# A per-expert output bias in a mixture-of-experts stage: loaded to one partition and multiplied in by TensorE, or loaded to all partitions and added by VectorE

## The diff under test

`b2` of the step's expert is loaded to each of the 125 partitions, 1 KB each, in place of one partition. TensorE's fifth product of the down layer is left out, and the fourth closes the accumulation. VectorE adds the bias to the PSUM result into a new SBUF tile `ready` and waits for that addition before it multiplies by the mask and adds to `y`. SyncE refills a buffer when that addition is done, where it waited for the down layer before.

```diff
-        b1, b2 = sb("b1", [128, WRING, HC]), sb("b2", [1, WRING, D])
+        b1, b2 = sb("b1", [128, WRING, HC]), sb("b2", [P, WRING, D])
...
-        mask = sb("row_mask", [P, 2, 1])
+        mask, ready = sb("row_mask", [P, 2, 1]), sb("rows_biased", [P, 2, D])
+        biased = c.sem("rows_biased")
...
                     if known(s, WRING):
-                        sp.wait_ge(down, s - WRING + 1)
+                        sp.wait_ge(biased, s - WRING + 1)
...
-                    sp.dma_start(b2[:, b, :], c.b2[ds(e, 1)]).then_inc(loaded[b], 16)
+                    sp.dma_start(b2[:, b, :], c.b2[ds(e, 1)].rearrange("a d -> (a d)").partition_broadcast(P)).then_inc(loaded[b], 16)
...
                     for m in range(HC):
-                        pe.matmul(c.ps[4 + b % 2][0:P, 0:D], h[:, b % 2, m, :], w2[:, b, m, :], start=(m == 0), stop=False)
-                    pe.matmul(c.ps[4 + b % 2][0:P, 0:D], c.ones[0:1, 0:P], b2[:, b, :], start=False,
-                              stop=True).then_inc(down, 1)
+                        mm = pe.matmul(c.ps[4 + b % 2][0:P, 0:D], h[:, b % 2, m, :], w2[:, b, m, :], start=(m == 0),
+                                       stop=(m == HC - 1))
+                    mm.then_inc(down, 1)
...
                     v.wait_ge(down, s + 1)
+                    v.tensor_tensor(ready[:, b % 2, :], c.ps[4 + b % 2][0:P, 0:D], b2[:, b, :], ALU.add).then_inc(biased, 1)
+                    v.wait_ge(biased, s + 1)
                     to = y[:, ds(j, 1), :]
-                    v.scalar_tensor_tensor(out=to, in0=c.ps[4 + b % 2][0:P, 0:D].unsqueeze(1), scalar=mask[:, b % 2, :],
+                    v.scalar_tensor_tensor(out=to, in0=ready[:, b % 2, :].unsqueeze(1), scalar=mask[:, b % 2, :],
                                            in1=to, op0=ALU.mult, op1=ALU.add).then_inc(kept, 1)
```

## The computation

```python
# E = 64 experts, D = 256, H = 512, N = 3125 tokens, TOP_K = 2, all float32
order = jnp.argsort(e_flat)                      # the 6250 (token, choice) rows, sorted by expert
buf   = ...                                      # the rows of x, grouped by expert
h1 = gelu(einsum('ecd,edh->ech', h, w1) + b1[:, None, :], approximate=False)
h2 = einsum('ech,ehd->ecd', h1, w2) + b2[:, None, :]      # b2 is the second expert bias, (64, 256)
y_s = h2 of each row
out = zeros((N, D)).at[tok_s].add(g_s[:, None] * y_s)     # g_s: the gate of the row
```

## The kernel as it stood

| what | value |
|---|---|
| median of 3 runs | 6697.21 us (6693.29 to 6702.34) |
| profiled execution: its own time | 6714.59 us |
| profiled execution: span | 6712.5 us |
| TensorE matmuls busy | 4809.3 us (72%) |
| VectorE busy | 3513.1 us (52%) |
| ScalarE busy | 1748.0 us (26%) |
| GpSimd busy | 2312.9 us (34%) |
| expert stage, first load to last store issued | 3090.8 to 3616.7 us of the span |

### Its profile

One profiled execution on the slowest core, in us unless ns is written; L12 is line 12 of the kernel. 1 busy time (PEld: TensorE's weight loads), 2 busy tenths in 40 slices (PEclk: granted clock), 3 DMA queues, 4 the chain that ended last, 5 costly groups with the idle time before them and its releaser, 6 DMA issues. The chain is left out here.

```text
span 6712.5 us, 116095 instructions
## 1 busy us (share of the span) xinstructions
PE 4809.3 (72%) x23510; PEld 3539.0 (53%) x23511; DVE 3513.1 (52%) x8354; ACT 1748.0 (26%) x4826; POOL 2312.9 (34%) x1849
## 2 busy tenths in 40 slices
PE   3588799666666659835995299477787777877775
PEld 1233499633333344434884145366666666666664
DVE  4566533377777740051221400676666776666675
ACT  2233211145444400111221001233322333223331
POOL 1000000255555200012000200388845888188870
PEclk9855699877777779977997599798898888988887
DMA  2222333455555303106995231254434555245441
GB/s 97 99 83 84 94 117 117 138 147 127 134 134 136 83 31 136 83 6 187 262 260 166 64 135 78 78 118 117 117 88 107 118 119 119 75 117 119 116 114 57
DMA packets 693923, 768.11 MB, mean 114 GB/s; under 512 B 402774, under 2 KB 559154, under 8 KB 690607
## 3 DMA queue, kind: packets, MB, share of 16 engines
q1 hardware_dynamic: 413805, 469.70, 23.0%
q0 software_dynamic: 276800, 293.32, 17.8%
q10 hardware_dynamic: 3130, 3.20, 0.1%
HBM read 625.48 MB, written 138.39 MB: 114 GB/s over the span
## 5 line engine op out<-in xcount | busy, mean ns | idle before, releaser
L2022 POOL DMA_INDIRECT rel_got<-x_table,tile_src x1275 | 1598.6, 1254 | 1184.0 <-POOLq L2377 537.5
L2084 PE MATMUL banks<-rel_hot,rel_msg 125*128 125x150 f32 x5880 | 1216.7, 336 | 320.4 <-ACT rel_msg L2056 319.0
L2084 PEld LDWEIGHTS banks<-rel_hot,rel_msg 125*128 125x128 f32 x5880 | 976.9, 222 | 418.5 <-DVE acc L2112 308.3
L826 POOL DMA_INDIRECT kv_rows<-kv_table,kv_idx x450 | 546.3, 1214 | 1439.4 <-issue 1120.9
L2056 ACT ACTIVATE rel_msg<-rel_prod 125x256 f32<-125x256 f32 x1470 | 612.0, 417 | 1403.1 <-DVE rel_prod L2125 1370.9
L2112 DVE TENSOR_TENSOR acc<-acc,banks 128x300 f32 x1470 | 684.4, 466 | 247.3 <-PE banks L2084 232.3
L2125 DVE TENSOR_TENSOR rel_prod<-rel_got,banks 125x256 f32<-125x256 f32 x1470 | 607.5, 414 | 370.8 <-issue 195.2
L2069 PE MATMUL banks<-ew_parts,rel_attr 99*125 99x256 bf16 x1470 | 469.6, 319 | 305.1 <-DMA rel_attr<-attr_parts 302.5
L1351 PE MATMUL banks<-sum_adj,nodes 125*128 125x500 f32 (+1 forms) x1400 | 560.6, 561 | 166.4 <-DMA sum_adj<-adj 166.3
L1351 PEld LDWEIGHTS banks<-sum_adj,nodes 125*128 125x128 f32 x1400 | 253.7, 194 | 473.7 <-issue 291.7
L957 ACT ACTIVATE nodes<-kv_rows,nodes 125x64 f32<-125x64 f32 x1800 | 454.0, 334 | 119.2 <-PE banks L887 118.0
(11 more groups left out here) (384 smaller groups left out, 6690.1 us busy)
## 6 DMA issues: line engine op xcount, KB each, us to landing
w<-in_w SPq DMA_DIRECT2D x226, 512.0 KB
sum_adj<-adj SPq DMA_DIRECT2D x24, 3173.8 KB
rel_attr<-attr_parts SPq DMA_DIRECT2D x1470, 46.9 KB, 2.9
kv_table<-stage SPq DMA_DIRECT2D x25, 2000.0 KB
adj<-adj_stage SPq DMA_DIRECT2D x125, 317.4 KB
rel_got<-x_table,tile_src POOLq DMA_INDIRECT x1275, 4.2
attr_parts<-nodes SPq DMA_DIRECT2D x10, 1992.2 KB
xr<-row_table SPq DMA_DIRECT2D x113, 125.0 KB
```

The lines of the kernel that those rows point to most:

```text
L826: pool.indirect_dma_start(kv[:, s % KVRING, :], None, c.kv_table, bass.IndirectOffsetOnAxis(c.kv_idx[:, s:s + 1], 0))\
L2022: pool.indirect_dma_start(got[:, t % TRING, :], None, table, bass.IndirectOffsetOnAxis(c.tile_src[:, t:t + 1], 0))\
L2084: mm = pe.matmul(c.ps[6 + r % 2][:, k * COLS:(k + 1) * COLS], msg[:, r % BUFS, k * 128:(k + 1) * 128], hot[:, r, :], start=True, stop=True)
```

## A guess before measuring

It took TensorE and a full DMA as almost equal limits of the expert stage. Added bytes, 41 to 55 us over 113 steps, VectorE under 1 us and slightly dearer packets made +50 us: 6747 us, range 6718 to 6795 us.

## Measured

Run time went up by 2.1%.

The kernel after takes 6841.94 us (6829.09 to 6843.78) beside 6699.45 us of the kernel before: a ratio of 1.021 with a 95% interval of 1.0192 to 1.0228, so 142 us slower. That is nearly three times the forecast of +50 us, and above the stated range, which ended at 6795 us.

The account below looks back on a forecast made before the run.

Parts of the forecast that it names:

- the price of the load: Expert stage: 124 KB more a step at 262 to 269 GB/s costs 0.36 to 0.49 us, 41 to 55 us over 113 steps.
- slightly dearer small packets: Expert-stage loads: an allowance for packet cost, included in taking +50 us from the 41 to 55 us; no size of its own.
- TensorE's relief: Expert stage: 0.69 us of bias matmuls leave each step, 78 us in all, shortening nothing if loads can't come faster.
- both limits were almost equal: Expert stage: TensorE, busy 50.00 us of 50, and the DMA, share 0.93, both nearly bound the 4.50 us step.
- The step of 3.95 us: Expert stage: cadence of SyncE issues before the queue is full, to which a step would fall if copies were almost free.
- the faster side: Expert stage: row copies cost the DMA almost nothing, TensorE's relief shows, kernel takes 6635 us; faster by over 0.2%: chance 0.07.
- VectorE's added operation: Expert stage: some 0.45 us a step fits into VectorE's idle time, costing under 1 us after the last step.
- The two side risks: Expert stage: repeated HBM row reads or partition-wide writes run below rate; idler TensorE gets less clock; range allows for some.
- The 56 waits of TensorE for the bias load: Expert stage: TensorE recorded waiting 56 times for the second bias load, cited with a 645 ns median issue as queue pushback.

## Review

### Why the prediction was wrong

**The main cause.** The change makes the bias load of each of 113 steps one of 125 KB over 125 partitions, and such a load is served by 5 of the 16 DMA engines. The load of the step's rows, which also has 125 partitions, was served by 5 already, and the lengths of the steps fit the same five for both (below). They became the slowest part of a step: it went from 4.51 to 5.60 us, 122 us in 112 steps, of the 142 us measured (6841.94 against 6699.45 us). Five measurements show it. In the kernel after, the DMA share stands at 0.28 to 0.32 of 16 engines for 1.5 us of a step, at 96 to 109 GB/s, while it reaches 389 GB/s elsewhere in the same step. With this load alone put into the kernel before, it took 1.0191 times as long, as against 1.021 for the whole change. With the same load over 128 partitions, 3 KB more, the loss shrank from 142 to 42 us. Over 127 partitions, a prime, it grew to 610 us in one run, with a DMA share of 0.07, one engine. And the counts of DMA packets under 512 bytes differ between these kernels as if each engine that takes part brought one more: 4 more a step over 125 partitions than for the load to one partition, 15 more over 128, none more over 127.

The Trainium skill has the rule, on the page DMA: Bandwidth & Descriptors, section Why a DMA increments its semaphore by 16 and not by 1: a DMA that SyncE issues uses the largest number of engines up to 16 that divides the slowest dimension of both sides, always the lowest-numbered ones. That is 5 engines for 125 partitions, 16 for 128 or 112, and 1 for 127. The traces agree: shares near 5/16 (0.31) with 125 and near 1/16 (0.06) with 127. That the two loads over 125 partitions fall on the same five is the page's statement. No trace here names the engines, but the steps agree: on two different fives no engine would carry more than the 90 KB that it did before, and the added bytes alone made only 4.86 to 4.99 us of a step, where 5.60 were measured.

**Where the sum went wrong: the price of the load.** This is the step that failed. The prediction took the DMA as one pipe: a mean share of 0.93 at 262 GB/s meant to it that the whole was full, and that 124 KB more would cost 0.36 to 0.49 us a step. That would have been right for an even load, and nearly is right for 128 partitions, where a step grew by 0.37 us (4.51 to 4.88). For 125 it grew by 1.09 us. So the forecast of a loss was no luck: more bytes in a stage that waits for its loads cost 42 us when they were spread over 16 engines. The other 100 of the 142 us are the uneven share of the engines, which the sum had at nothing but an allowance for "slightly dearer small packets". The sum has to be made for the most loaded engines. The two weight loads, over 128 partitions, give each engine 64 KB a step; a load of 125 KB on five engines gives each of those 25 KB more. The third column is an estimate, the 4.42 us of the first line times the ratio of the KB:

| the loads of a step | KB on the fullest engine | scaled from 4.42 us | measured step |
|---|---|---|---|
| as before (rows on 5, bias 1 KB on one), TensorE relieved | 64 + 25 + 1 = 90 | | 4.42 us |
| bias over 125 partitions, on 5 engines | 64 + 25 + 25 = 114 | 5.60 us | 5.60 us |
| bias over 128 partitions, on 16 engines | 64 + 25 + 8 = 97 | 4.76 us | 4.88 us |
| bias over 127 partitions, on 1 engine | 64 + 25 + 127 = 216 | 10.6 us | 9.81 us |
| rows over 112 partitions, on 16 engines | 64 + 7 + 1 = 72 | 3.54 us | 4.17 us |

90 KB in 4.42 us are 21 GB/s, which is what one engine was seen to move in the low stretches (96 to 109 GB/s for five). That the second line meets 5.60 to the last digit is in part luck: with the same load put into the kernel before a step took 5.69 us. In the third line the DMA as a whole is near full (a share of 0.96). The last line doesn't follow the scale: with the fullest engine relieved, SyncE ends the step, as its issues follow each other at 4.20 us by the mean even when the queue takes each at once.

**That TensorE's relief would be worth nothing: right.** The 0.69 us of bias matmuls were taken off a stage in which TensorE was busy all the time, and with these left out and the bias load still on one partition (VectorE adding zeros in its place) the kernel took 0.9998 times as long (0.9989 to 1.0008). The step fell from 4.51 to 4.42 us and met the loads there. The reading that both limits were almost equal was right too, but the limit of the loads was the five engines: with the rows loaded over 112 partitions in addition it gave way, and the kernel took 0.9945 times as long as the kernel before. The step of 3.95 us that the prediction took as the floor of the faster side was not there to be had: SyncE kept that cadence in the first steps only and needed 4.20 us later.

**That VectorE's added operation would fit in: right.** It is in the run with the bias load on one partition and VectorE adding zeros, which lost nothing.

**The two side risks.** Repeated reads of one HBM row were named as a way to be slower still, and cheap copies of it as the way to be faster. Neither holds: 125 different rows in place of 125 copies gave 1.0213 against 1.021. A lower granted clock for an idling TensorE was named as well. In the kernel after the granted clock is 0.90 to 0.92 early in the stage and 0.97 to 1.00 in the rest. With the new load alone, and TensorE's bias product left in, it was 1.00 early and 0.97 later, and 131 us were lost all the same. It is not the cause.

**What the trace of before could have told.** A mean DMA share of 0.93 hid that in some half microseconds of each step it fell to 0.39 to 0.44:

```profile
3309.50:3310.00 0.50, 0.50 (x6) 0.50 (x6) 0.36 (x1) 0.00 (x0) 0.00 (x0) 1.00 0.39 123
3310.00:3310.50 0.50, 0.50 (x7) 0.50 (x6) 0.45 (x2) 0.00 (x0) 0.00 (x0) 1.00 0.43 154
...
3311.50:3312.00 0.50, 0.50 (x4) 0.44 (x3) 0.00 (x0) 0.39 (x2) 0.00 (x0) 1.00 1.04 360
```

This is the kernel before. With engines idle at 123 to 154 GB/s and 360 GB/s a microsecond after that, the mean of 262 GB/s was no ceiling of the DMA (with the rows over 112 partitions it moved 278 by the mean), and a load like the one of the rows had to be priced by the stretch in which only its few engines work.

The 56 waits of TensorE for the bias load, which the prediction took as a sign that the loads were nearly the limit, say little:

```profile
PEld banks L1672 <- DMA b<-in_b: 140.2, 56, 116.3
...
PEld banks L1672 <- issue: 19.4, 56, 0.5
```

Of the 140.2 us, 116.3 are the one wait ahead of the first step. The other 55 take 0.43 us by the mean, hardly more than the 0.35 us (19.4 / 56) of those in which TensorE waited for nothing that the profile shows.

### What to carry to other kernels

Before adding a load in a stage that waits for loads, sum the bytes on the fullest DMA engine, not the bytes of the stage: look at how many engines each load is split over (its partition count and that count's divisors) and at half-microsecond stretches of the DMA share. If a tile has 125 partitions, consider allocating and loading 128: here 3 KB more took the loss from 142 to 42 us, each against the kernel before that ran beside it. A busy engine that is relieved while a load has only 0.09 us of room gives back no more than that.

### What the runs showed of the hardware

- One DMA engine moved 19 to 25 GB/s while few were busy: 96 to 109 GB/s with five, 23 to 25 GB/s with one. With nearly all busy in the kernel before, 258 to 269 GB/s at a share of 0.93 are 17 to 18 GB/s for each.
- The number of partitions of a broadcast load changed the kernel's time by its divisors and not by its size: 125, 127 and 128 partitions took 6841.94, 7320.42 and 6755.91 us. The counts of small DMA packets give 5, 1 and 16 engines for them.
- SyncE issued the five loads of a step every 4.20 us by the mean where the queue took each at once, and every 3.95 us in the first steps.
- In the run with 127 partitions TensorE's granted clock fell to a mean of 0.76, where it was idle for about 4 us in each step of 9.8 (121 us of 300, in which there are 31 steps); in the kernel after, with 1.6 us idle in steps of 5.6 (85 us of 300, 54 steps), it was 0.99 over the same stretch.
